# The last four stores of a bilinear feature interaction divided by rows

**Profile.** How to read it: one execution, slowest core, us unless ns; L and a number is a source line. 1 busy time by engine, 2 the same in 40 slices (tenths; PEclk the granted TensorE clock), 3 DMA queues, 4 the chain that set the end, 5 groups by cost and what they waited for, 6 DMA issues and landing times.

```text
span 125.6 us, 1576 instructions; the slowest of 8 cores (122.2 to 125.6 us)
## 1 busy us (share of the span) xinstructions
PE 88.6 (71%) x492; PEld 76.9 (61%) x492; DVE 83.5 (67%) x131; ACT 84.7 (67%) x160; POOL 54.3 (43%) x62
## 2 busy tenths in 40 slices
PE   0002669888999599969949995999499959991000
PEld 0001358667998499959948994899399948770000
DVE  0070585777999369969982899599539986995000
ACT  4334932859999779989996899799948995500000
POOL 2002032370279808882994478467926672000000
PEclk9999999999999769999995899999859999999755
DMA  2989999999999999999999999999999999999950
GB/s 40 317 260 314 329 329 302 349 360 430 387 331 339 344 351 346 351 336 354 331 354 336 354 349 351 354 339 354 349 351 354 346 341 351 346 344 356 351 210 23
DMA packets 6344, 40.86 MB, mean 325 GB/s; under 512 B 704, under 2 KB 704, under 8 KB 5824
## 3 DMA queue, kind: packets, MB, share of 16 engines
q1 hardware_dynamic: 6336, 40.77, 95.3%
HBM read 8.26 MB, written 32.51 MB: 325 GB/s over the span
## 4 chain that ended last, share of the span: by engine, by line
PE 54%; ACT 14%; issue 8%; DMA 6%; DVE 4%; POOL 3%; DVEq 0%; SPq 0%; POOLq 0%; ACTq 0%
PE slot L326 43%; PE turn_bank L310 12%; DMA x_sb<-x 6%; DVE stage L368 4%; ACT xT L270 3%; ACT w_sb L280 3%; ACT xT L269 3%; ACT xT L267 2%; POOL x_parts L221 2%; ACT x_parts L257 2%; POOL w_sb L231 1%; DVEq L107 0%; SPq L189 0%; POOLq L230 0%; ACTq L264 0%
## 5 line engine op out<-in xcount | busy, mean ns | idle before, releaser
L368 DVE TENSOR_TENSOR stage<-slot,x_sb 128x928 f32<-128x928 f32 (+16 forms) x124 | 78.0, 685 | 19.6 <-PE slot L326 18.3
L326 PE MATMUL slot<-w_sb,xT 128*128 128x512 f32 (+9 forms) x368 | 79.8, 364 | 12.4 <-issue 6.0
L326 PEld LDWEIGHTS slot<-w_sb,xT 128*128 128x128 f32 x368 | 61.8, 205 | 20.6 <-issue 8.5
L231 POOL TENSOR_TENSOR w_sb<-w_raw,w_sb 64x864 fp32r<-64x864 f32 (+23 forms) x24 | 30.0, 1248 | 21.9 <-issue 15.0
L221 POOL TENSOR_TENSOR x_parts<-x_sb,x_parts 128x256 f32<-128x256 f32 x32 | 23.7, 745 | 27.3 <-ACT x_parts L257 25.9
L310 PE MATMUL turn_bank<-ident,x_parts 128*128 128x128 f32 x124 | 21.3, 300 | 12.4 <-POOL x_parts L221 12.3
L267 ACT CAST xT<-turn_bank 128x512 fp32r<-128x512 f32 (+1 forms) x32 | 18.2, 569 | 16.9 <-PE turn_bank L310 16.9
L310 PEld LDWEIGHTS turn_bank<-ident,x_parts 128*128 128x128 f32 x124 | 16.0, 154 | 15.5 <-issue 10.6
L280 ACT CAST w_sb<-w_raw 64x992 fp32r<-64x992 f32 (+30 forms) x31 | 19.0, 618 | 3.7 <-DMA w_raw<-w 3.1
L269 ACT CAST xT<-turn_bank 64x512 fp32r<-64x512 f32 (+1 forms) x32 | 18.2, 570 | 0.4
L270 ACT CAST xT<-turn_bank 64x512 fp32r<-64x512 f32 (+1 forms) x32 | 18.1, 565 | 0.4
## 6 DMA issues: line engine op xcount, KB each, us to landing
out<-stage SPq DMA_DIRECT2D x32, 992.0 KB, 11.1
x_sb<-x SPq DMA_DIRECT2D x4, 1024.0 KB, 13.4
w_raw<-w SPq DMA_DIRECT2D x8, 496.0 KB, 19.6
```

The costliest lines, as they stand in the source:

```text
L231: nc.gpsimd.tensor_tensor(low, raw, high.bitcast(fp32), ALU.subtract).then_inc(w_lo_by_pool, 1)
L326: done = nc.tensor.matmul(slot[number % SLOTS][:, m * BANK + lo:m * BANK + hi], stacked[:, h, r:r + ROWS], w_sb[c % W_CHUNKS][:, a + lo:a ...
L368: done = nc.vector.tensor_tensor(stage[:, s % STAGES, a:b].rearrange("b (p e) -> b p e", e=E), slot[number % SLOTS][:, m * BANK:m * BANK + ...
```

**Old kernel.**

| | before |
|---|---|
| time, median of 3 | 127.15 us (126.47 to 127.98) |
| profiled execution, its own time | 127.4 us |
| its span, slowest core (core 2) | 125.6 us |
| spans of the 8 cores | 122.2 to 125.6 us |
| busy: PE, DVE, ACT, POOL | 88.6, 83.5, 84.7, 54.3 us |
| SyncE's DMA queue | 6336 packets, 40.77 MB, 95.3% of 16 engines |
| HBM read, written | 8.26 MB, 32.51 MB, 325 GB/s over the span |

**Computes.**

```python
# feature_emb (2048, 32, 64) float32, bilinear_W (496, 64, 64) float32
i_idx, j_idx = jnp.triu_indices(32, k=1)
v_i = feature_emb[:, i_idx, :]
v_j = feature_emb[:, j_idx, :]
proj = jnp.einsum('bpd,pde->bpe', v_i, bilinear_W)
return proj * v_j                      # (2048, 496, 64) float32
```

**Modification.** The stores of steps 28 to 31 are issued in three parts each: rows 0 to 111, and then the remaining 16 rows as 8+8 (step 28), 12+4 (step 29), 14+2 (step 30) and 15+1 (step 31). Each of the eight small parts has a semaphore of its own, and SyncE waits for all of them at the end. The other 28 stores, and what the other engines do, stay as they are.

```diff
     STAGES = 12
+    STORE_ROWS = {STEPS - 4: [112, 8, 8], STEPS - 3: [112, 12, 4], STEPS - 2: [112, 14, 2], STEPS - 1: [112, 15, 1]}
...
+        rest_stored = {(s, n): sem(f"rest_stored{s}_{n}") for s in STORE_ROWS for n in range(1, len(STORE_ROWS[s]))}
...
                 sp.wait_ge(unit_done, units_through[s])
-                sp.dma_start(out_v[c, t, :, :], stage[:, s % STAGES, :]).then_inc(stored[s % STAGES], 16)
+                last = STORE_ROWS.get(s, [ROWS])
+                sp.dma_start(out_v[c, t, 0:last[0], :],
+                             stage[0:last[0], s % STAGES, :]).then_inc(stored[s % STAGES], 16)
+                for n in range(1, len(last)):
+                    lo, hi = sum(last[:n]), sum(last[:n + 1])
+                    sp.dma_start(out_v[c, t, lo:hi, :],
+                                 stage[lo:hi, s % STAGES, :]).then_inc(rest_stored[s, n], 16)
...
             for s in range(STEPS - STAGES, STEPS):
                 sp.wait_ge(stored[s % STAGES], 16 * (s // STAGES + 1))
+            for s, n in rest_stored:
+                sp.wait_ge(rest_stored[s, n], 16)
```

**Forecast.** The prediction took the kernel to be bound by its stores where the change acts, with 16 DMA engines fully busy at 341 GB/s. Weighing both straggler cases gave 127.15 - 0.4 = 126.8 us, 8 in 10 between 125.6 and 128.0.

**Effect.** New time over old: 1.0094, so slower.

The changed kernel took 128.42 us (median of 14 runs, 127.3 to 129.45) beside 127.03 us before (14 runs): a ratio of 1.0094, 95% interval 1.0069 to 1.012, a small loss. Two of these 14 runs, and a few of the experiments', were in a slower state, with the cores of a die longer at a lower clock, and are left out of the ratios and the mean spans. The profiled execution took 127.96 us, its span on the slowest core was 126.1 us (125.6 us before).

What follows compares the result with a forecast made beforehand.

Steps and rivals of the forecast that it cites:

- Eight more issues should hide behind the queue: At SyncE's last four stores: eight more issues and their waits hide behind the 11.1 us a store takes to land.
- Bytes stay the same, and parts of 8, 12, 14 and 15 rows use that many engines: In the divided stores: unchanged bytes; such parts use only that many engines, always the first; the remainders again the first.
- Late engines at the end of the row, or in the middle: On core 2's two stragglers: gain of 1.1 to 1.5 us if among the last engines, loss of about 0.4 if middle.
- Perfect balance would save at most some 2.3 us: In core 2's tail from 122 us: sharing 4.0 engine-us by all 16 engines would save at most some 2.3 us.
- The strongest way to the slower side, 128.5 us: At the kernel's end: stragglers are the first engines, get up to four more rows, 127.15 + 1.4 = 128.5 us.

**Why the prediction was wrong.**

The main cause of the loss is the small size of the parts: parts of 16 rows and fewer, which give an engine at most one row per DMA. With each of the last four stores divided into 112+16 rows the four small parts cost 0.58%, with 96+16+16 the eight cost 1.15%, in the change itself eight cost 0.94% (1.01% when repeated), while dividing the same stores 64+64 or 32+32+32+32, without a small part, gave ratios of 0.9995 and 0.998. Putting 64+16+16 rows in the place of three of the four 32-row parts, with the same number of DMAs, brought the ratio from 0.998 to 1.0216. Two things are not separated. The divisions without small parts were measured on one chip and the experiments with them on three others, each beside the kernel before on the same chip. And every small part took its rows from the last 32 of the 128, so it isn't shown that the number of rows costs the time and not their place.

- **"Eight more issues should hide behind the queue": wrong, this is the step that failed.** The forecast reasoned that a store stands 11.1 us in the queue, so that eight more issues and their waits cost nothing, and gave the extra DMAs no price at all. In the change issuing two small parts took SyncE up to 3.3 us on core 2, where a whole store's issue takes 0.33 us, the last main part went out 3.7 us after the last product, and the DMA engines' share fell to 0.84 and 0.70 between 116 and 118 us. The price in time, from the divisions with equal rows on all engines, is 0.7 us for four small parts (0.58% of 128.7 us) and 1.5 us for eight (1.15% of 128.2 us), about 0.18 us each. Eight at that price are 1.4 us, enough for the whole loss (0.94% of 127.0 us are 1.2 us, the medians differ by 1.4 us). The price is rough: the interval for the eight is 0.6 to 2.3 us, and the eight 16-row parts of 64+32+16+16 cost 2.8 us, 0.34 us each.
- **Bytes stay the same, and parts of 8, 12, 14 and 15 rows use that many engines: right as far as it shows.** The forecast expected a part of so many rows to use as many engines, always the first ones. The 64 extra packets are 8+8+12+4+14+2+15+1, one completion for each engine of each part. The Trainium skill (DMA: Bandwidth & Descriptors, "Why a DMA increments its semaphore by 16 and not by 1") says that a transfer uses the greatest number of engines up to 16 that divides its outer dimension, and the lowest-numbered ones. The trace agrees with the number; which engines they are it doesn't label.
- **Late engines at the end of the row, or in the middle: they are in the middle.** The forecast weighed a gain of 1.1 to 1.5 us, if the late engines are the last ones, against a loss of 0.4 us, if they are in the middle. If all parts start at the same engine, the landings show where they are. On core 0 of the changed kernel the 112 rows of step 29 landed last at 119.0 and 119.5 us on the two late engines; the 12-row part had landings at 119.5 and 120.0, the 4-row part none after 116.8, and of step 28 the 8-row part had one late landing (116.5) where the 112 rows had two (116.3 and 117.5). So one late engine is the fifth to eighth and the other the ninth to twelfth; they got one row more and one fewer. The forecast said that a late engine in the middle loses about 0.4 us for its one row; that term is small beside the DMAs' own price, and equal rows with eight small parts were no faster than the change. By the same reading the engine that ended the kernel on core 2, the slowest, is the one with a row fewer: its rows of step 28 landed at 117.0 us, when both 8-row parts were complete at 114.8 us, and its last ones at 125.1 and 125.5 us. So the uneven rows don't explain the loss there. The hoped-for 1.1 to 1.5 us from late engines at the end of the row had no object. The same page of the Trainium skill ("Latency and other measured facts") lists engines 7 and 15 as usually slower, and puts it down, as a best guess, to the descriptor rings of software-generated DMAs. This kernel's DMAs are all on the hardware queue, and by the landings its late engines can include 7, counted from 0, but not 15.
- **"Perfect balance would save at most some 2.3 us": too small, and without effect on the outcome.** Two engines did end late, and on the even cores only. But the sum starts at 122 us, and the engines ran dry from 120 us on, as the kernel before shows on core 2:

```profile
120.00:121.00 1.00, 0.00 (x0) 0.00 (x0) 0.00 (x0) 0.00 (x0) 0.00 (x0) 0.50 0.68 270
121.00:122.00 1.00, 0.00 (x0) 0.00 (x0) 0.00 (x0) 0.00 (x0) 0.00 (x0) 0.50 0.34 143
```

  From there the shares add up to 1.27 us for all engines, so that balance would end at 121.3 us instead of 124.5, 3.2 us earlier. Nothing in the change shortened the tail: the share behind 122 us on core 2 is 0.12, 0.06 and 0.03 after, 0.11, 0.10 and 0.02 before.
- **The strongest way to the slower side, 128.5 us, came near the number by luck, on another road.** It needed the first engines to be the late ones. The single last row, on one engine with four rows more than before, landed at 122.0 us on core 2, and the kernel's last landing was at 125.5: the first engine didn't set the end.

How a small part costs its time is settled only in part. With 64+32+16+16 rows the kernel's end follows SyncE: on core 2 the four issues of the first divided store took 4.7 us (with 32+32+32+32 1.8 us), the last issue ended on average 10.9 us after the last product (7.8 us), and the last landing followed 2.2 us later; on core 1 the engines moved 230 to 242 GB/s instead of 345, though they count as busy. Whether the held SyncE slows the engines or the reverse isn't shown. In the change the last issue ended 5.6 us after the last product with 4.5 us still to the last landing, and the same eight parts on steps 20, 24, 28 and 31, where the last main part went out 0.03 us after the last product, cost more (1.46%). There it isn't a late main part, nor the crowding of the parts. It shows on the late engines of the even cores, whose spans carry the loss (+1.1 us against +0.2 us on the odd cores when the change was repeated; with the small parts issued by ScalarE and with 64+32+16+16 rows the odd cores lost as well, 1.6 and 3.9 us). In the profiled runs the last engine landed its rows of the last store's main part 2.1 to 3.2 us behind the median of the 16 before, 1.1 to 3.9 us in the change (2.9 to 4.4 us when repeated), 2.9 to 5.0 us with its parts spread out, 3.3 to 4.5 us with 112+16, and 0.8 to 2.6 us with 64+64. What holds these engines up isn't shown. Single row packets, each one row of 7,936 bytes, took over 0.5 us on even and odd cores of the change alike (9 to 69 on a core from 110 us on), but the trace doesn't label their engines, and such packets also appear with 64+64, without a loss. Left untried: small parts and large ones on one chip, small parts from other rows, one small part in the middle of the kernel, and the uneven rows without any small part.

**What to carry to other kernels.**

A transfer that rides behind a full queue is not free: price an extra DMA by its size, since dividing 128 rows into 64+64 cost nothing here, and a part of 16 rows of 7.9 KB, one for each engine, cost about 0.18 us, and 0.34 us in one kernel. Before rows are shifted between DMA engines to shorten a tail, find out which engines are late, for example from the landings of parts that use few engines; and compare the greatest possible gain (here some 3.2 us) with what the needed parts cost. When a trace shows a plausible stall, as the held SyncE did, test the same stall in a kernel that should suffer from it: with 64+64 rows SyncE was held as well, its last issue ended on average 4.7 us after the last product, and nothing was lost.

**What the runs showed of the hardware.**

- In the kernel before SyncE issued each of the 32 stores in 0.33 to 0.35 us on every core. Among the divided stores a single issue took 0.2 to 3.3 us: 0.5 to 2.5 us for 64 rows, 0.4 to 3.3 us for 16, 0.2 to 1.6 us for one. The rule behind it wasn't found.
- On cores 0, 2, 4 and 6 two of the 16 DMA engines landed their rows of the last store 1.7 to 3.2 us behind the median of the 16 before the change; on cores 1, 3, 5 and 7 the last one was 0.6 to 1.6 us behind. The mean spans were 126.1 against 124.0 us on one chip. A row packet takes 300 ns when the other engines are done and about 366 ns when all run.
- With the last four stores divided 32+32+32+32 this difference nearly went: 125.3 against 124.6 us (126.1 against 123.8 us before on that chip), with the longest span 0.3 us shorter and the time unchanged.
- Completion packets are cheap by themselves: they are recorded with 9 ns each in the median, and with 192 more of them (32+32+32+32) the kernel's time didn't rise.
